# Swapping stationary and moving operand in the last layer of a recommendation tower

### What is the reference?

```python
e = jnp.stack([tbl_0[ids[:, 0]], ..., tbl_25[ids[:, 25]]], axis=1)
sd = jnp.einsum('bfd,bd->bf', e, dense)
ss = jnp.einsum('bfd,bgd->bfg', e, e)
iu, ju = jnp.triu_indices(26, k=1)
z = jnp.concatenate([dense, sd, ss[:, iu, ju]], axis=1)
h = jnp.concatenate([z, dense], axis=1)         # 2048 x 607
h = jnp.maximum(h @ W_top1 + b_top1, 0.0)       # 607 x 512
h = jnp.maximum(h @ W_top2 + b_top2, 0.0)       # 512 x 256
y = h @ W_top3                                  # 256 x 1
```

### Which lines change?

Layer 3 takes h2 as the stationary operand and the column of w3 as the moving one. The result of a tile is then one column on 128 partitions instead of one row on one partition; y_sb and psY change shape with it, and the store reads 4 bytes from each of 128 partitions into the same 512 contiguous bytes.

```diff
-        y_sb = sb("y_sb", [1, P])
+        y_sb = sb("y_sb", [P, 1])
...
-        psY = psF[0:1, KT, :]
+        psY = psF[:, KT, 0:1]
...
                 nc.scalar.copy(y_sb[:, :], psY).then_inc(y_copied, 1)
                 act.wait_ge(y_copied, 2 * pair + (q + 1))
-                act.dma_start(out[:, bass.ds((2 * pair + q) * P, P)], y_sb[:, :]).then_inc(y_stored, 16)
+                act.dma_start(out[:, bass.ds((2 * pair + q) * P, P)].rearrange("o p -> p o"),
+                              y_sb[:, :]).then_inc(y_stored, 16)
...
                 pe.wait_ge(h2_ready, (2 * M2) * pair + (M2 * q + M2))
                 for k in range(M2):
-                    last = nc.tensor.matmul(psY, w3s[:, k:k + 1], h2[:, k, :],
+                    last = nc.tensor.matmul(psY, h2[:, k, :], w3s[:, k:k + 1],
                                             start=(k == 0), stop=(k == M2 - 1))
                 last.then_inc(l3_done, 1)
```

### What did one profiled run look like?

How to read it: one execution, slowest core, us unless ns; L and a number is a source line. 1 busy time by engine, 2 the same in 40 slices (tenths; PEclk the granted TensorE clock), 3 DMA queues, 4 the chain that set the end, 5 groups by cost and what they waited for, 6 DMA issues and landing times.

```text
span 374.0 us, 14838 instructions
## 1 busy us (share of the span) xinstructions
PE 345.2 (92%) x6476; PEld 322.1 (86%) x6476; DVE 232.8 (62%) x134; ACT 153.7 (41%) x393; POOL 262.1 (70%) x284
## 2 busy tenths in 40 slices
PE   1877997899999999999999999999999999999977
PEld 1766897789998899989998899988999899988875
DVE  4796998187925788087861879247980878612330
ACT  1688272236324443245322363244431554223723
POOL 6777777777777777777777777777777777777100
PEclk9999999999999999999999999999999999999999
DMA  6993479222322233223231323222232212121000
GB/s 164 261 230 83 121 190 253 60 76 75 76 68 63 71 77 70 64 61 80 70 78 49 77 65 81 65 62 71 71 74 61 61 56 56 49 56 53 24 4 2
DMA packets 23798, 31.10 MB, mean 83 GB/s; under 512 B 6706, under 2 KB 17858, under 8 KB 23772
## 3 DMA queue, kind: packets, MB, share of 16 engines
q0 software_dynamic: 8832, 18.11, 18.9%
q1 hardware_dynamic: 14908, 12.62, 13.6%
q10 hardware_dynamic: 32, 0.01, 0.0%
HBM read 30.70 MB, written 0.01 MB: 82 GB/s over the span
## 4 chain that ended last, share of the span: by engine, by line
PE 82%; DVE 9%; issue 5%; ACT 2%; DMA 1%; SPq 0%; ACTq 0%; DVEq 0%
PE psT L647 34%; PE psG L696 13%; PE psM L728 12%; PE psT L666 8%; PE psM L741 7%; DVE hot L547 6%; PE psM L719 3%; DVE low L562 2%; PE psM L749 2%; DMA raw<-tbl 1%; PE psM L709 1%; ACT emb L412 0%; PE psT L728 0%; DVE gram L573 0%; ACT h L452 0%
## 5 line engine op out<-in xcount | busy, mean ns | idle before, releaser
L341 POOL DMA_INDIRECT rows<-tbl,idx x272 | 257.4, 946 | 83.8 <-issue 80.8
L547 DVE TENSOR_TENSOR hot<-ids_here,psR 125x2048 fp32r<-125x2048 int16 (+1 forms) x70 | 169.4, 2451 | 17.0 <-PE psT L647 12.4
L573 DVE STREAM_TRANSPOSE gram<-psG 128x864 f32<-128x864 f32 (+1 forms) x32 | 43.4, 1441 | 110.6 <-PE psG L696 110.6
L647 PE MATMUL psT<-hot,high 125*128 125x256 f32 x596 | 86.8, 289 | 6.6 <-DVE low L562 4.6
L647 PEld LDWEIGHTS psT<-hot,high 125*128 125x128 f32 x596 | 75.7, 189 | 9.7 <-issue 4.9
L647 PE MATMUL psT<-hot,low 125*128 125x256 f32 x596 | 82.7, 282 | 0.0
L647 PEld LDWEIGHTS psT<-hot,low 125*128 125x128 f32 x596 | 76.1, 188 | 0.0
L402 ACT COPY emb<-psT 128x128 f32<-128x128 f32 x70 | 28.5, 407 | 97.2 <-PE psT L647 91.9
L696 PE MATMUL psG<-emb 128*27 128x27 f32 x4096 | 54.7, 193 | 7.9 <-issue 3.1
L696 PEld LDWEIGHTS psG<-emb 128*27 128x27 f32 x4096 | 45.0, 104 | 18.4 <-issue 13.2
L412 ACT COPY emb<-psT 128x512 f32<-128x512 f32 (+1 forms) x80 | 43.6, 557 | 18.2 <-PE psT L666 18.2
(11 more groups left out here) (38 smaller groups left out, 124.4 us busy)
## 6 DMA issues: line engine op xcount, KB each, us to landing
ids_here<-picks SPq DMA_DIRECT2D x70, 64.0 KB, 3.0
rows<-tbl,idx POOLq DMA_INDIRECT x272, 3.1
raw<-tbl SPq DMA_DIRECT2D x6, 448.0 KB
raw<-tbl SPq DMA_DIRECT2D x3, 560.0 KB
rows<-dense SPq DMA_DIRECT2D x16, 64.0 KB
w1p<-w_pairs SPq DMA_DIRECT2D x1, 702.0 KB
gram<-w_dense SPq DMA_DIRECT2D x1, 512.0 KB, 10.2
w2s<-w SPq DMA_DIRECT2D x1, 512.0 KB
```

Source lines behind the costliest of these rows:

```text
L341: pool.indirect_dma_start(out=rows[q][:, s, :], out_offset=None, in_=tables[f], in_offset=bass.IndirectOffsetOnAxis(ap=idx[:, tile, f:f + ...
L547: nc.vector.tensor_tensor(hot[k % HOTS][:, 0:ch, :], ids_here[k][0:KR, :].unsqueeze(1).broadcast_to([KR, ch, 2 * P]), psR[0:KR, row_at[ch] ...
L573: nc.vector.transpose(dst, src).then_inc(gram_turned, 1)
L647: last = nc.tensor.matmul(bank[:, 0:2, :], part, one, start=(m == 0), stop=(m == len(parts) - 1))
```

### How long did it take before?

| | |
|---|---|
| time, median of 3 | 377.02 us |
| the profiled execution's own time | 375.77 us |
| its span | 374.0 us |
| TensorE busy (matmul / weight load) | 345.2 us (92%) / 322.1 us (86%) |
| VectorE, ScalarE, GpSimd busy | 232.8, 153.7, 262.1 us |
| granted TensorE clock | 1.0 |
| chain that ended last | PE 82%; DVE 9%; issue 5%; ACT 2%; DMA 1% |
| layer 3 (L749) on that chain, whole span | 2% |
| packets of all DMA queues | 23798 |

### What was expected?

TensorE was taken to bound the kernel, with 82% of the chain that ended last. 0.3 us in the loop plus 0.3 us at the end gave 377.6 us, range 376.5 to 379.0.

### What happened to the run time?

Slower: a run takes 13.2% more time than it did.

The changed kernel takes 430.85 us (median of 4, 423.64 to 434.84) beside 376.81 us before (median of 4, 375.73 to 377.12): the ratio is 1.132, with a 95% interval of 1.125 to 1.138. The profiled execution after took 423.64 us, with a span of 421.8 us, against 375.77 and 374.0 us before. The prediction was 377.6 us.

A forecast was written before the change was run, and what follows sets the result against it.

The forecast's parts named there:

- fifteen of the sixteen stores cost nothing: In the loop: the fifteen stores before the last are waited for a tile later and cost 0 us.
- The end of the span: After the last tile: layer 3, copy, store; the end gains 0.1 us and loses 0.3 to 0.7 us on the store.
- The smaller terms: At the end: layer 3's four matmuls again about 0.6 us; the copy falls from 0.26 to about 0.15 us.
- the limit moves from streaming to loading: Layer 3 in the loop: loads gain about 0.44 us a tile, streams lose 0.44 us, so the sum stays.
- The sign of the edge: Layer 3's load after h2's activation, no longer hiding the following load: slower by 0 to 1 us in all, likeliest 0.3.
- The way to the other side: Layer 3's first load hides behind the transposes: 0.1 us saved a tile, 1.6 in all, 375.8 us; faster by over 0.2%: 0.12.

### Why was the prediction wrong?

**The step that failed** is that fifteen of the sixteen stores cost nothing. The prediction had TensorE bound the kernel, with the stores beside it but for the last, and judged a store by whether anything waits for it. That TensorE bounds it was true before the change (busy 345.2 of 374.0 us). But after it, the six stretches of the loop in which a store is followed by the products grew by 42.4 us together. One wait for such a store did come, 1.25 us; the large cost has no wait on a store at all. It shows as TensorE standing for up to 5.6 us in the middle of a run of 128 products.

**The main cause** is the store. The change turned one row of 512 bytes into 128 pieces of 4 bytes that lie side by side in DRAM. With that store alone, and layer 3 as before, the kernel took 444.4 us beside 376.6 us. With the same number of pieces of the same size, but each starting 64 bytes behind the last, in a scratch tensor, the whole changed kernel took 375.2 us beside 377.1 us, and with their starts 512 bytes apart 375.7 us beside 376.6 us. With the pieces together again, in a scratch tensor, it took 435.6 us. So it is neither the operands, nor the count of pieces, nor their size alone, nor the tensor, but that many small writes lie closer together than 64 bytes. Sent in about a microsecond, they take some 7 us more to complete. That they are written one after the other, each waiting for its neighbour, fits this, and is argued, not seen; and how wide the stretch is within which they hinder each other was not measured.

The Trainium skill, page "DMA: Bandwidth & Descriptors", section "Specifications", says that below 512 bytes a DMA engine does a read-modify-write. By it alone, pieces 64 bytes apart should suffer like those side by side; they completed in 1.8 us against 8.3 us. So a price for each small write, wherever it goes, is not what this kernel paid; whether a read-modify-write is what makes neighbours slow, no run here shows.

**How a late store stops TensorE.** While the writes were open, the gathers' packets were slow too: 103.8 us per DMA engine in all, against 70.7 us, and 411 ns a packet within 8.5 us of a store's issue, against 138 ns before. TensorE's holes stand between products with no wait between them, or just behind them ahead of layer 1. Those above a microsecond began 2.4 to 6.2 us behind a store, and only where products follow it: stretches that begin with such a store grew by 42.4 us in the six pairs ahead of the last, those that begin with the store ahead of the look-ups shrank by 4.3 us. Moving the first store of each pair into the look-ups brought the kernel from 13.2% to 3.1% over the one before. The products take 71 to 101 matmuls a microsecond (128 in 1.81 us before, in 1.27 us after), the look-ups about 8 (8 in 1.05 us). This is what a TensorE short of instructions would look like.

The Trainium skill, page "Runtime: NRT & Kernel Launch", section "Instruction fetch mechanics", says that each engine's sequencer drives a DMA queue of its own to fetch the next page of instructions. In the last pair the packet times of the traces agree. Before the change a 16 kB packet of the instruction queue started at 357.46 and took 1.29 us; TensorE stood from 358.51 for 1.55 us. At the same place after the change the packet started at 394.78 and took 3.06 us, and TensorE stood from 395.89 for 3.14 us; with the store alone changed it was 2.83 and 2.89 us. Each time the hole began about 1.1 us behind the packet's start and ended 1.1 to 1.3 us behind its end. No instruction packet took over 1.5 us in the kernels whose pieces were not side by side. That these packets carry TensorE's instructions is not recorded, but a late packet and a long hole go together here. Inside the loop, between 128 and 377 us, the trace has no packet of this queue (19 in all, with the change and without), so how the supply was cut there, where most of the loss lies, stays open.

**The clock.** The prediction had no term for it. Where TensorE had stood idle for some microseconds, the granted clock fell to 0.50, the 1.2 GHz level, and 14 matmuls of layer 1 then took 3.17 us, where 24 take 2.94 us at full clock. TensorE's busy time grew by 13.1 us though it ran the same 6476 matmuls; its idle time grew by 34.7 us, of which 6.6 us stand behind the last copy. These two make the 47.8 us.

**The end of the span.** The prediction added 0.3, perhaps 0.7 us to a 1.5 us store, by the 1.8 us of a load of 128 pieces. The store took 8.3 us, 6.8 us more. This term was mis-sized: a load from DRAM in 128 pieces of 104 bytes was taken as the scale for writes of 4 bytes into one run of 512 bytes. The smaller terms held: the four matmuls 0.61 us where about 0.6 were forecast, the copy 0.16 us where 0.15 were.

**The operands.** The prediction said that the limit moves from streaming to loading and that the sum stays, with 0 to 1 us lost at the edges. The loads did go from 82 to 191 ns. The sign of the edge was wrong: with the swap alone the kernel took 374.6 us beside 376.6 us (ratio 0.991 to 0.998). The way to the other side that the prediction named was that one-column streams let layer 3's first load hide behind the transposes ahead and save 0.1 us a tile. At the two places looked at 0.09 us were saved there, and another 0.07 and 0.17 us behind layer 3, which it did not name. It had this as what would make the whole kernel faster; the loss from the store buried it.

### What carries over to other kernels?

Before a result is turned so that each partition holds one small element of a row in DRAM, look at where the pieces land: 128 writes of 4 bytes side by side took 8 us to complete here, while the same pieces 64 bytes apart took 1.8 us. Such a store is not free for being off the chain of waits; here it held up the gathers, and an engine that runs many short instructions may stop behind it and lose its clock as well. When "issue" grows in a group that has no wait in the program, compare the start of the holes with the DMA issues just ahead of them. One row of 512 bytes kept the whole gain here: with the swap and a row store the kernel took 374.6 us.

### What did the runs show of the hardware?

- 128 writes of 4 bytes into 512 contiguous bytes of DRAM completed 7.7 to 8.8 us behind their issue, at the end of the span of four kernels, though the last packet started 1.0 us behind it; 64 bytes apart 1.8 us, 512 bytes apart 1.9 us. One row of 512 bytes took 1.5 us.
- Issuing a store of 128 pieces held ScalarE's queue 0.34 us, against 0.21 us for one row, wherever the pieces went.
- With 16 such stores in a kernel, the packets of the gathers took 46 to 67% more time (103.4 to 118.4 us per DMA engine against 70.7 us). The packets of SyncE's loads took 31 ns near a store in the changed kernel, as before the change, and 42 ns in two other kernels with such stores.
- A 16 kB instruction packet took 0.9 to 1.5 us in the kernels without such stores, and up to 3.8 us in those with them.
- A matmul of 128x1 with a load of 128 columns is no slower in a row of four than one of 128x128 with a load of one column: 0.61 and 0.60 us.
